# First node layer and BatchNorm moments inside the edge stage, 128 nodes at a time

### Which function is being tuned?

```python
# L0: edge layer
e = edge_feats @ W_e + b_e
m = relu(e + node_feats[src])
agg = segment_sum(m, dst)
h = agg + (1.0 + eps) * node_feats
z = h @ W1 + b1                       # 6250 x 256
mu, var = mean(z, axis=0), mean(square(z - mean(z, axis=0)), axis=0)   # BatchNorm over nodes
z = relu((z - mu) * rsqrt(var + BN_EPS) * gamma + beta)
x = layernorm(x + z @ W2 + b2)
# L1: three times, with self loops added to the edges
deg = segment_sum(ones, dst); dinv = rsqrt(deg); norm = dinv[src] * dinv[dst]
h = relu(segment_sum((h @ W)[src] * norm, dst) + b)
# end
out = layernorm(x + h)
```

### What does the change do?

From a group on at which the windows should have passed a tile of 128 nodes, the tile counts as finished: its degrees are stored to HBM, TensorE multiplies it by W1 beside the window product, and VectorE adds the bias and writes both halves of z over `acc` (rows 0 and 1). Every fourth tile VectorE takes the moments of the 512 nodes. 45 tiles (CUT = 5760 nodes) go this way; the last TL = 490 nodes run behind the last window as one block, into `ztail`. The condition that the windows have passed is worked out beside the other checks of the edge order and joins the flag that selects the general path. The rectification reads `acc` and `ztail` and writes `z`. Since row 1 of `acc` now holds z, the degrees come back from HBM by a broadcast transfer after the last rectification, and the first block of counts, which lies over row 0, is loaded in two parts after the rectification too. ScalarE rectifies five blocks ahead instead of two, its first two widenings move behind the last turned tile, the last groups' window, chunk and edge products are reordered, and the last three take-aparts of the counts follow the aggregate of the moments. The general path gets matching steps, which are left out below.

```diff
     NB8 = cdiv(NT, 8)
+    def reached(g):
+        return N * (max(g - LATE, 0) / G) ** 2
+
+    ride, t = {}, 0
+    for g in range(1, G - 2):
+        if g != FLAG_STEP and reached(g - 1) >= P * (t + 1) + 0.5:
+            ride[g] = t
+            t += 1
+    NR = len(ride)
+    CUT = NR * P
+    TL = N - CUT
+    ranges = [(512 * b, min(512 * b + 512, CUT)) for b in range(cdiv(CUT, 512))]
+    NZ = len(ranges)
...
@@ -168,6 +187,7 @@
         zf = z[:, :, :].rearrange("p a n -> p (a n)")
 
         gath = work[:, 0:R * J * F].rearrange("p (r j f) -> p r j f", r=R, j=J)
+        ztail = work[:, 0:2 * TL].rearrange("p (h n) -> p h n", h=2)
         eaT = work[:, 4096:4096 + RE * HP * P].rearrange("p (r j e) -> p r j e", r=RE, j=HP)
         onehot_at = here()
         onehot = sb("onehot", [P, 2, J, W])
...
@@ -222,6 +243,7 @@
         ring = psA[:, :, :].rearrange("p b n -> p (b n)")
         wins = [b[:, 0:2 * W].rearrange("p (a w) -> p a w", a=2) for b in (psS, psA[:, RING, :])]
         flag_row = psS[0:1, 2 * P:3 * P]
+        zwins = [b[:, Z_AT:Z_AT + 2 * P].rearrange("p (h n) -> p h n", h=2) for b in (psS, psA[:, RING, :])]
         offsets = [b[:, OFFSETS:OFFSETS + W] for b in (psS, psA[:, RING, :])]
         x_in = sem("x_in")
         idx_in = [sem(f"idx_in{i}") for i in range(2)]
...
@@ -721,16 +770,26 @@
                 if s == EARLY:
                     sp.wait_ge(lows_in, 2)
                     sp.dma_start(xn[:, :, :], x_rows[:, :, :]).then_inc(x_in, 16)
+                if s in ride:
+                    t = ride[s]
+                    sp.wait_ge(win_added, s - 1)
+                    if t >= 1:
+                        sp.wait_ge(deg_out, 16 * t)
+                    sp.dma_start(degs[t:t + 1, :], acc[0:1, 1, P * t:P * t + P]).then_inc(deg_out, 16)
+                if s == G - 3:
+                    sp.wait_ge(win_added, G)
+                    sp.wait_ge(deg_out, 16 * NR)
+                    sp.dma_start(degs[NR:NT, :], acc[0:1, 1, CUT:NP].rearrange("o (t p) -> o t p", p=P)).then_inc(deg_out, 16)
                 at = numbers(SPE, tab[2:3, HQ * s:HQ * s + HQ], 0, NBLK + 6)
                 if s == G - 1:
                     sp.sem_inc(tab_read, 1)
                 for i in range(HQ):
+                    if HQ * s + i == HQ * (G - 3) + SLOTS:
+                        either(sp, SPE, 0, general_sum_sp)
+                        at = numbers(SPE, tab[2:3, HQ * s:HQ * s + HQ], 0, NBLK + 6)
                     store(HQ * s + i, at[i])
 
-            either(sp, SPE, 0, general_sum_sp)
-
-            sp.dma_start(degs[:, :], acc[0:1, 1, 0:NP].rearrange("o (t p) -> o t p", p=P)).then_inc(deg_out, 16)
-            sp.wait_ge(deg_out, 16)
+            sp.wait_ge(deg_out, 16 * (NR + 1))
             sp.dma_start(degt[:, :], degs[:, :]).then_inc(deg_in, 16)
 
             for i in range(SLOTS):
@@ -739,7 +798,11 @@
                 for b in range(NCB):
                     q = unit(lay, b, 0)
                     if lay == 0 and b == 0:
-                        sp.wait_ge(mlp_mm, NB)
+                        sp.wait_ge(y_ok, 2 * (NB // 2))
+                        sp.dma_start(counts[0][:, 0:EARLY_K, :], adj[:, 2:2 + EARLY_K, :]).then_inc(a_early, 16)
+                        sp.wait_ge(y_ok, 2 * NB)
+                        sp.dma_start(counts[0][:, EARLY_K:CB, :], adj[:, 2 + EARLY_K:2 + CB, :]).then_inc(a_in[0], 16)
+                        continue
                     elif lay == 0 and b == 1:
                         for r in range(NB4):
                             n = min(4, NT - 4 * r)
...
@@ -887,24 +952,28 @@
 
             either(act, ACTE, 0, general_sum_act)
 
-            act.wait_ge(tab_read, 1)
-            for b in range(NB):
-                n = min(512, N - 512 * b)
-                act.wait_ge(mlp_mm, b + 1)
-                if NP + 512 * b + n > taken_at and NP + 512 * (b - 1) + 512 <= taken_at:
+            act.wait_ge(mlp_mm, 1)
+            for h in range(2):
+                act.activation(ztail[:, h, :], psE0[:, 4 * h:4 * h + 4, :].rearrange("p a e -> p (a e)")[:, 0:TL], ACT.Identity,
+                               bias=cols[:, h:h + 1]).then_inc(tail_ok, 1)
+            act.wait_ge(bn_ok, 2)
+            act.activation(bn[:, :, 2], bn[:, :, 1], ACT.Sqrt, bias=tiny[:, 0:1]).then_inc(root_ok, 1)
+
+            def rectified_bn(b):
+                lo, hi = 512 * b, min(512 * b + 512, N)
+                if NP + hi > taken_at and NP + lo <= taken_at:
                     act.wait_ge(apart_ok, HQ * G)
+                if NP + hi > table_at and NP + lo <= table_at:
+                    act.wait_ge(tab_read, 1)
                 for h in range(2):
-                    act.activation(z[:, h, 512 * b:512 * b + n], psE[b % 2][:, 4 * h:4 * h + 4, :].rearrange(
-                        "p a e -> p (a e)")[:, 0:n], ACT.Identity, bias=cols[:, h:h + 1]).then_inc(z_ok, 1)
-            act.wait_ge(bn_ok, 2)
-            for h in range(2):
-                act.activation(bn[:, h, 2:3], bn[:, h, 1:2], ACT.Sqrt, bias=tiny[:, 0:1]).then_inc(root_ok, 1)
-
-            def rectified_bn(b):
-                n = min(512, N - 512 * b)
-                for h in range(2):
-                    act.activation(z[:, h, 512 * b:512 * b + n], z[:, h, 512 * b:512 * b + n], ACT.Relu,
-                                   bias=bn[:, h, 3:4], scale=bn[:, h, 2:3]).then_inc(y_ok, 1)
+                    if lo < CUT:
+                        cut_at = min(hi, CUT)
+                        ins = act.activation(z[:, h, lo:cut_at], acc[:, h, lo:cut_at], ACT.Relu, bias=bn[:, h, 3:4], scale=bn[:, h, 2:3])
+                    if hi > CUT:
+                        cut_at = max(lo, CUT)
+                        ins = act.activation(z[:, h, cut_at:hi], ztail[:, h, cut_at - CUT:hi - CUT], ACT.Relu,
+                                             bias=bn[:, h, 3:4], scale=bn[:, h, 2:3])
+                    ins.then_inc(y_ok, 1)
 
             def deviation(b):
                 n = min(4, NT - 4 * b)
...
@@ -935,20 +1004,24 @@
                     act.activation(to, fro, ACT.Copy).then_inc(wide_act, 1)
 
             act.wait_ge(bn_ok, 3)
-            for b in range(2):
+            for b in range(AHEAD):
                 rectified_bn(b)
             for b in range(NB4 + 4):
-                if b + 2 < NB:
-                    rectified_bn(b + 2)
+                if b + AHEAD < NB:
+                    rectified_bn(b + AHEAD)
+                if b + AHEAD == NB:
+                    act.wait_ge(y_ok, 2 * NB)
+                    act.wait_ge(deg_out, 16 * (NR + 1))
+                    act.dma_start(acc[:, 1, 0:NP], degs[:, :].rearrange("t p -> (t p)").partition_broadcast(P)).then_inc(dr_in, 16)
                 if 1 <= b <= NB4:
                     deviation(b - 1)
-                if b == 6:
+                if b == NB4 - 2:
                     act.wait_ge(col_mm, 1)
                     act.activation(dinv_c[:, :], psS[:, 0:NT], ACT.Sqrt, bias=1.0).then_inc(dev_c, 1)
                 if b >= 4:
                     take_turned(b - 4)
-                if b in (5, 9):
-                    widen_act(unit(0, 0, (b - 5) // 4), 0)
+            for c in range(WIDE):
+                widen_act(unit(0, 0, c), 0)
 
             def last_deviation(b):
                 tiles = tiles_of(b)
...
@@ -977,6 +1050,7 @@
                         if ready_after(c) == g:
                             widen_act(unit(lay, 0, c + WIDE), 0)
                 if lay == 0:
+                    act.wait_ge(dr_in, 16)
                     root_of_degrees(0)
                 for b in range(1, NCB):
                     for c in range(PIECES):
...
@@ -1014,6 +1088,12 @@
                 if s == FLAG_STEP:
                     pe.wait_ge(bad_ok, 1)
                     pe.transpose(flag_row, flag[:, 1:2], ident[:, :]).then_inc(over_mm, 1)
+                if s in ride:
+                    t = ride[s]
+                    if t == 0:
+                        pe.wait_ge(par_in, 16 * N_PAR)
+                    for h in range(2):
+                        pe.matmul(zwins[s % 2][:, h, :], w1[:, P * h:P * h + P], acc[:, 0, P * t:P * t + P], start=True, stop=True)
                 for j in range(columns(s)):
                     pe.matmul(wins[s % 2][:, 0, :], gath[:, s % R, j, :], onehot[:, s % 2, j, :], start=(j == 0), stop=(j == columns(s) - 1))
...
@@ -1054,29 +1134,26 @@
                     chunk_pair(HP * s + i, at[i], at[HP + i], at[2 * HP + i])
 
             chunk_pairs(0)
-            for s in range(G - 2):
+            for s in range(G - 3):
                 window(s)
                 edge_product(s + 2)
                 chunk_pairs(s + 1)
+            window(G - 3)
+            chunk_pairs(G - 2)
+            edge_product(G - 1)
             window(G - 2)
             window(G - 1)
             chunk_pairs(G - 1)
 
             pe.wait_ge(win_added, G)
-            pe.wait_ge(par_in, 16 * N_PAR)
 
             either(pe, PEE, 0, general_sum_pe)
 
```

(132 more changed lines are left out.)

2 lines of the change are left out of this document (added).

### Where does the old version spend its time?

How to read it: one execution, slowest core, us unless ns; L and a number is a source line. 1 busy time by engine, 2 the same in 40 slices (tenths; PEclk the granted TensorE clock), 3 DMA queues, 4 the chain that set the end, 5 groups by cost and what they waited for, 6 DMA issues and landing times.

```text
span 2958.1 us, 43255 instructions
## 1 busy us (share of the span) xinstructions
PE 2324.7 (79%) x13136; PEld 1945.2 (66%) x13265; DVE 2434.6 (82%) x4247; ACT 1600.2 (54%) x2902; POOL 1544.7 (52%) x1687
## 2 busy tenths in 40 slices
PE   5777767777777777677767767677999999999998
PEld 4555556666566565555655656556788888888887
DVE  8999999999899998989999999987889854455554
ACT  5555555555555555555555555547655554445444
POOL 7777777777777777777777777752000000000111
PEclk9888888888888888888888888889999999999999
DMA  5445444444444444444444444433333333333432
GB/s 206 126 127 176 128 129 129 133 129 131 129 129 133 127 133 128 130 133 128 130 130 129 133 129 133 127 109 129 128 128 128 150 128 128 133 145 144 156 148 88
DMA packets 157585, 394.57 MB, mean 133 GB/s; under 512 B 36944, under 2 KB 100587, under 8 KB 151979
## 3 DMA queue, kind: packets, MB, share of 16 engines
q1 hardware_dynamic: 104620, 278.06, 26.3%
q0 software_dynamic: 51008, 105.74, 13.9%
q10 hardware_dynamic: 1728, 7.92, 0.7%
HBM read 286.78 MB, written 104.80 MB: 132 GB/s over the span
## 4 chain that ended last, share of the span: by engine, by line
POOL 46%; PE 31%; issue 16%; DVE 5%; ACT 2%; DMA 1%; DVEq 0%; SPq 0%; POOLq 0%; ACTq 0%
POOL work L787 46%; PE psE L1169 14%; PE psA L1169 14%; DVE z L1338 1%; PE psA L1109 1%; DVE work L1320 1%; ACT wide L935 0%; DMA work<-in_x_flat,idx 0%; ACT wide L933 0%; PE psA L1034 0%; PE psE L1077 0%; DVE work L1346 0%; DVE work L1345 0%; PE psE L448 0%; PE psA L1077 0%
## 5 line engine op out<-in xcount | busy, mean ns | idle before, releaser
L787 POOL DMA_INDIRECT work<-in_x_flat,idx x1563 | 1487.4, 952 | 481.4 <-issue 474.6
L448 PE MATMUL psE<-we,work 128*128 128x256 f32 x1564 | 596.4, 522 | 206.1 <-DVE work L1320 190.4
L1338 DVE TENSOR_SCALAR z<-iota_r,key,scale 128x490 bf16<-128x490 f16 x1563 | 713.6, 519 | 0.8 <-DVE key L1220 0.4
L857 ACT ACTIVATE z<-psA 128x490 int32 x392 | 223.8, 571 | 708.6 <-PE psA L1034 692.2
L448 PEld LDWEIGHTS psE<-we,work 128*128 128x128 f32 x1564 | 421.7, 270 | 118.1 <-issue 35.8
L865 ACT ACTIVATE z<-iota_c,low 128x128 bf16<-128x128 f16 x1563 | 475.4, 389 | 0.0
L1169 PE MATMUL psE<-wide,halves 128*128 128x500 f32 (+1 forms) x2058 | 448.2, 375 | 5.8 <-ACT halves L964 5.4
L445 PEld LDWEIGHTS psE<-edge_bias,ones_b 128*128 128x128 bf16 x391 | 45.0, 115 | 583.5 <-issue 526.2
L935 ACT ACTIVATE wide<-counts 128x1500 fp32r<-128x1500 uint8 (+2 forms) x182 | 273.6, 1503 | 281.5 <-PE psE L1169 140.2
L445 PE MATMUL psE<-edge_bias,ones_b 128*128 128x512 bf16 x262 | 134.3, 513 | 367.5 <-DVE work L1320 361.5
L1169 PEld LDWEIGHTS psE<-wide,halves 128*128 128x128 f32 x2058 | 363.9, 189 | 74.6 <-issue 7.1
(11 more groups left out here) (184 smaller groups left out, 2334.5 us busy)
## 6 DMA issues: line engine op xcount, KB each, us to landing
counts<-adjacency SPq DMA_DIRECT2D x36, 3062.5 KB, 9.9
adjacency<-work SPq DMA_DIRECT2D x392, 245.0 KB
work<-in_edge_cols SPq DMA_DIRECT2D x196, 256.0 KB
work<-in_x_flat,idx POOLq DMA_INDIRECT x1563
counts<-adjacency SPq DMA_DIRECT2D x3, 1592.5 KB, 6.4
acc<-in_x_cols ACTq DMA_DIRECT2D x1, 3136.0 KB, 23.0
xn<-in_x_rows SPq DMA_DIRECT2D x1, 3136.0 KB
x_spill<-xn SPq DMA_DIRECT2D x12, 256.0 KB, 2.2
```

The costliest lines, as they stand in the source:

```text
L448: mm = pe.matmul(psE0[0:n, 2 * q:2 * q + 2, :].rearrange("p j f -> p (j f)"), eaT[:, slot, q, 0:n], we[:, :], start=False, stop=True, skip ...
L787: gp.indirect_dma_start(gath[:, g % R, j, :], None, x_flat[:, :], bass.IndirectOffsetOnAxis(ap=idx[:, g, j:j + 1], axis=0)).then_inc(rows_ ...
L857: act.activation(taken[:, w % TAKEN, :, :], ring[:, bass.ds(at, 2 * HC)].rearrange("p (a n) -> p a n", a=ODD), ACT.Copy).then_inc(evac_ok, 1)
L1338: ve.tensor_scalar(hot[:, k % RB, :], iota_r[:, :, 0:2 * HC // ODD], key[:, k:k + 1], scale[:, k:k + 1], ALU.is_equal, ALU.mult).then_inc( ...
```

### How long did it take before?

| | |
|---|---|
| median of 3 runs | 2960.77 us (2959.99 to 2961.45) |
| profiled execution, its own time | 2959.89 us |
| its span | 2958.1 us |
| TensorE (PE) busy | 2324.7 us, 79% |
| VectorE (DVE) busy | 2434.6 us, 82% |
| ScalarE (ACT) busy | 1600.2 us, 54% |
| GpSimd (POOL) busy | 1544.7 us, 52% |
| granted TensorE clock, mean | 0.893 |

### What was expected?

The prediction took GpSimd's gathers to pace the edge stage and the work behind the last window addition to be serial. Its terms, 27 + 1 - 4 = 24 us, gave 2937 us, range 2931 to 2946.

### Faster or slower?

New time over old: 0.9915, so faster.

| | before | changed |
|---|---|---|
| median of 4 runs | 2960.87 us (2959.99 to 2961.45) | 2935.21 us (2933.95 to 2937.4) |
| profiled execution, its span | 2958.1 us | 2932.2 us |
| granted TensorE clock, mean | 0.893 | 0.888 |

The ratio is 0.9915, 95% interval 0.9901 to 0.9929: 25.7 us faster (interval 21 to 29 us), inside the predicted range and 1.8 us under the predicted time.

What follows compares the result with a forecast made beforehand.

Steps and rivals of the forecast that it cites:

- The main cause: Last window addition to first rectification: 12 of 13 serial blocks removed, about 9 us left, rectification starting 27 us earlier.
- What is added to the edge stage: Edge stage: some 33 us added on VectorE against about 170 us of slack over 196 groups; gathers not expected to lengthen.
- The strongest opposite case: Edge stage: VectorE's additions hold up the gather ring, 33 us exposed with 24 gained, 2970 us; slower given 0.04.
- The last groups: End of the edge stage: the reordered last windows may give 1 us more.
- What is given back: Behind the first rectification, at LayerNorm and the first high half: 4 us lost in the forecast's sum.
- the two widenings: After the last turned tile: two of 3.1 us delay the first high half 6.5 us, less 3.3 of earlier TensorE idle.
- the later loads of counts and degrees: After the rectification: loads issued later than before should still land during the second product; no separate size given.
- The third term: Rectification: five blocks ahead instead of two delay the first LayerNorm by 2 us but cost little later.

### Why was the prediction right?

**The main cause.** Behind the edge stage everything used to wait, one step after another, for the first node layer and its moments over all 13 blocks. With 45 of 49 tiles done inside the edge stage, the stretch from the last window addition to the first rectification is 8.9 us long instead of 36.2. That is 27.3 us, more than the whole gain of 25.7; the terms beside it add 3.8 us and take 5.1. The prediction said 27 us for this term, from the steps that stay (one product, an eviction pair, a moment pair, the aggregate, a take-apart pair, the coefficients), about 9 us, and it was 8.9.

**What that term consists of was not seen.** The prediction put it down to 12 blocks of work. But 6.3 us of it were ScalarE's wait for SyncE to have read a table that lies under the eighth block of z, placed ahead of the first. In the kernel before with this wait alone moved to the block that needs it, the stretch took 29.9 us and the whole kernel 2952.8 us against 2960.3. So about 21 us come from the rest of what the change did there, the work that moved above all, and 6.3 us could have been had with a few lines. The changed kernel has that wait at the block that needs it too, so its 27.3 us hold both. The sum was right, since it was drawn from end marks.

**What is added to the edge stage costs almost nothing.** The prediction held that GpSimd's gathers set the pace and VectorE has about 0.9 us to spare in each group (9.2 us over the ten groups of 100 us). Of the 33 us added to VectorE 29.9 us reappear as less waiting for gathered rows, and from the first to the last gather it took 1962.9 us against 1962.6. With the moments issued three times, some 29 us more, that distance was 1962.8 us and the kernel took 2938.7 us against the changed kernel's 2935.2 (21.6 and 25.7 us less than the runs of before beside each). The 2.6 us that the trace shows of it stand in the last groups, behind which no gather is left to wait for. The strongest opposite case, VectorE's additions exposed and 2970 us, is refuted.

**The last groups gave 2.5 us, not 1.** From the last gather to the last window addition the kernel before took 7.95 us and the changed one 5.5. With the old order put back it was 8.45 us, and the kernel took 2937.4 us. TensorE's granted clock fell to 0.50 there in both executions with the old order and stayed at 1.00 in the changed kernel. One execution with the new order (the widenings of the counts moved, which run only later) had the low clock as well, and took 7.5 us. So at a low clock the order is worth 0.5 to 1.0 us, about what was predicted, and the other 2.0 us went with the clock, which the prediction didn't have. Whether the new order also keeps the clock up isn't shown: between these two marks it was up in four of five traces with the new order and in none of three with the old.

**A start 1.7 us earlier wasn't foreseen.** The first gather came at 6.5 us in the changed kernel and between 6.4 and 6.75 us in all variants of it, but at 8.1 in the kernel before and with its wait moved. GpSimd waited there for the load of the indices, which was issued at 0.76 us in both and landed at 7.84 us in the kernel before and at 6.18 us in the changed one. The loads around it are the same, issued up to 0.1 us apart; why the indices landed earlier wasn't tested.

**What is given back was about right, 5.1 us instead of 4, for a reason only half seen.** The prediction priced the two widenings, which now follow the last turned tile, and held that the later loads of counts and degrees should still land during the second product. That last step was off: the last product by W2 ended at 2015.5 us, the second part of the counts landed at 2017.1 and the degrees at 2021.3. The profile shows no engine waiting for either. What counted was that the degrees' broadcast, 3.1 MB from HBM to 128 partitions in 16.0 us, was issued just ahead of the store of x1. The first three pieces of that store took 15.7 to 16.3 us to landing, and with the broadcast issued 19 us later 7.4 to 7.8 us. The start of the convolutions waits for this store, because the halves lie over its source. Two holders stood side by side: the store (until 2030.5) and the two widenings (until 2030.3). From the first rectification to the first wide product the changed kernel took 49.95 us, with the broadcast issued 19 us later 47.8, with the widenings moved back into the loop 50.1, and with both 44.7; the kernel before took 45.75. The kernel with both took 2929.5 us, 29.9 us less than its runs of before. So 5.3 us of what the change could have given were held there, and most of the widenings' part shows only once the store is out of the way. The third term, rectifying five blocks ahead instead of two, came as predicted: ScalarE's first LayerNorm root came 9.9 us behind the first rectification instead of 7.5, and since the kernel with both edits is through this stretch 1.1 us sooner than the kernel before, it cost nothing that shows at the end.

### What carries over to other kernels?

Work that runs one step after another behind a long stage is nearly free inside it, if another engine sets that stage's pace: read the idle time of the receiving engine per group, and expect the added time to be taken out of exactly that wait, except in the last groups. Before moving work, look at what ended each wait in the stretch; here a wait ahead of the wrong block was worth 6.3 us by itself. Whoever moves data out of the way and back pays the transfer at the place where others need the same DMA engines, so issue what is needed late behind what is needed soon; here that took 2.2 us out of the stretch by itself. A second holder of equal length hides what removing the first is worth, so both must be taken away together. And a median over all pieces of a store can hide that its first pieces were held up; look at when the last one lands.

### What did the runs show of the hardware?

A 3.1 MB transfer issued by ScalarE held up stores of 256 KB that SyncE issued right behind it, though the two have queues of their own. From 2012 to 2020 us of the changed kernel SyncE's queue moved 0.33 MB with 12.9% of the DMA engines' time, and ScalarE's 2.43 MB with 77.8%; with the broadcast issued 19 us later SyncE's queue moved 2.50 MB in these 8 us. The Trainium skill, DMA: Bandwidth & Descriptors, section "Issuing engines are not separate DMA queues", says that transfers of all engines run on the same 16 DMA engines and interleave; this trace agrees. The broadcast isn't the whole difference from the kernel before, where a piece took 2.2 us: without it the first three still took 7.4 to 7.8 us, behind the load of 1592.5 KB of counts that SyncE issued 0.4 us ahead of them. What that load costs wasn't tested.

The kernel with the early widenings took 7.5 us from the last gather to the last window addition, where the same code took 5.5 us in the changed kernel. The order of the last groups is the same in both; TensorE's granted clock isn't. TensorE in that kernel and then in the changed one:

```profile
1971.14 1.02 PE L474 MATMUL psE<-we,work 128*128 128x256 f32 x4 [2.91 <-DVE work L1401]
1972.00 3.44 PE L1097 MATMUL psS<-onehot,work 128*128 128x72 f32 x16
...
1978.53 3.61 PE L1152 MATMUL psE<-acc,w 128*128 128x490 f32 x4 [0.38 <-issue]
```

```profile
1970.42 1.02 PE L474 MATMUL psE<-we,work 128*128 128x256 f32 x4 [1.08 <-DVE work L1402]
1971.28 1.93 PE L1098 MATMUL psS<-onehot,work 128*128 128x72 f32 x16
```

Behind an idle time of 2.91 us the clock fell to 0.50 of full speed (1.2 GHz) from about 1972.1 to 1982.4 us, and the 16 window products took 3.44 us; behind one of 1.08 us it stayed at 1.00 (2.4 GHz) until past 1980, and they took 1.93 us. The product of the last 490 nodes took 3.61 us instead of 1.88. These two account for 3.2 of the 3.7 us by which the first rectification came later there. The idle time alone doesn't tell what the clock will do: with the moments three times TensorE idled 2.61 us at the same place and kept 1.00, and in the kernel before it idled 2.10 us and fell to 0.50.

```profile
1973.11 1.02 PE L474 MATMUL psE<-we,work 128*128 128x256 f32 x4 [2.61 <-DVE work L1402]
1973.97 1.93 PE L1098 MATMUL psS<-onehot,work 128*128 128x72 f32 x16
```

```profile
1971.07 0.38 PE L445 MATMUL psE<-edge_bias,ones_b 128*128 128x512 bf16 x1 [2.10 <-DVE work L1320]
```

The clock may be why the changed kernel's four runs lie in two pairs, 2934.0 and 2937 us, but the execution that was profiled is one of the faster, so this wasn't shown.
